# Later variances and their power moved behind other work of the first batch; preparation ahead of turning in a batch's first block

### What is the reference?

```python
def _layernorm(x, axis=-1, eps=1e-05):
    m = jnp.mean(x, axis=axis, keepdims=True)
    v = jnp.var(x, axis=axis, keepdims=True)
    return (x - m) / jnp.sqrt(v + eps)

# x, ctx_1024: (4, 256, 128) float32; 16 heads of 8; 8 experts of width 256, the best 2 are used
def _L0_xattn_ref(query, key, value, Wq, bq, Wk, bk, Wv, bv, Er):
    ...
    q = (jnp.einsum('bsd,ed->bse', query, Wq) + bq).reshape(B, S, H, dh).transpose(0, 2, 1, 3)
    k = (jnp.einsum('bsd,ed->bse', key, Wk) + bk).reshape(B, S, H, dh).transpose(0, 2, 1, 3)
    v = (jnp.einsum('bsd,ed->bse', value, Wv) + bv).reshape(B, S, H, dh).transpose(0, 2, 1, 3)
    QEr = jnp.einsum('bhsd,ld->bhsl', q, Er_s)
    Srel = _skew(QEr)
    QK = jnp.einsum('bhsd,bhtd->bhst', q, k)
    attn = (QK + Srel) / math.sqrt(dh)
    causal = jnp.tril(jnp.ones((S, S), dtype=bool))
    attn = jnp.where(causal[None, None], attn, -jnp.inf)
    attn = jax.nn.softmax(attn, axis=-1)
    out = jnp.einsum('bhst,bhtd->bhsd', attn, v)
    ...

def _L0_ffn_ref(x, gate, W1, b1, W2, b2):
    raw_gate = jax.nn.softmax(jnp.einsum('btd,de->bte', x, gate), axis=-1)
    ...
    h = jax.nn.relu(jnp.einsum('btd,edh->beth', x, W1) + b1[None, :, None, :])
    expert_out = jnp.einsum('beth,ehd->betd', h, W2) + b2[None, :, None, :]
    out = jnp.einsum('bte,betd->btd', gate_topk, expert_out)
    return out

x = x + _L0_xattn_ref(_layernorm(x, axis=-1), ctx_1024, ctx_1024, ...)
x = x + _L0_ffn_ref(_layernorm(x, axis=-1), ...)
```

### What was edited?

Four things move, and nothing is computed otherwise. VectorE's variances of tiles 2 and 3 (batch 1) go behind the copies of K_LN_T in block 0, those of tiles 4 to 7 (batches 2 and 3) from block 2 to block 6. GpSimd's power for tiles 2 and 3 stays ahead of the expansions of batch 1, that for tiles 4 to 7 goes behind batch 1's expansions and heads. In blocks 8 and 16 TensorE does the preparation step (K_LN_T) before it turns the block before.

```diff
@@ -161,6 +161,7 @@
 FIRST_STEPS = (LN_T, Q, Q_T, KV, ROWS_0, ROWS_1, ROWS_2, ROWS_3)
 STEPS = (K_LN_T, V_Q, Q_T, ROWS_0, ROWS_1, ROWS_2, ROWS_3)
 ROWS_STEPS = (ROWS_0, ROWS_1, ROWS_2, ROWS_3)
+LATE_VARIANCES = 6
 DIAGONAL_AT = STEPS.index(Q_T)
 
 VALUES_T, LN2_T, GATE = range(3)
@@ -174,6 +175,7 @@
            if n // PER_BATCH + 1 < B and n % PER_BATCH < len(STEPS) else [] for n in range(BLOCKS)]
 
 
+PREP_FIRST = {PER_BATCH * _b for _b in range(1, B - 1)}
 VALUES_AT = {LAST_BLOCK[_u] + 2 - _u % 2 + LAG: _u for _u in range(TILES - 1)}
 TILE_AT = [[] for n in range(BLOCKS)]
 for _j in range(B):
@@ -531,10 +533,13 @@
             pool.wait_ge(heads0_ready, 1)
             expand(1)
             heads(0, 1)
-            for i, (u0, u1) in enumerate(((2, 4), (4, TILES))):
-                pool.wait_ge(var_ready, i + 2)
+            def first_power(i, u0, u1):
+
+                pool.wait_ge(var_ready, i + 1)
                 pool.tensor_tensor(rstd[:, u0:u1], var_eps[:, u0:u1], minus_half[:, u0:u1], ALU.pow
                                    ).then_inc(rstd_ready, 1)
+
+            first_power(1, 2, 4)
             for b in range(1, B):
                 expand(2 * b)
                 if b == 1:
@@ -544,6 +549,7 @@
                 expand(2 * b + 1)
                 if b == 1:
                     heads(1, 1)
+                    first_power(2, 4, TILES)
             power(B - 2)
             power(B - 1)
 
@@ -787,10 +793,14 @@
                     values(VALUES_AT[n])
                 if n == 0:
                     keep_clock(WARM[-1], sc[1])
+                if n in PREP_FIRST:
+                    for b, step in PREP_AT[n]:
+                        prep(b, step)
                 for m in TURN_AT[n]:
                     turn(m)
-                for b, step in PREP_AT[n]:
-                    prep(b, step)
+                if n not in PREP_FIRST:
+                    for b, step in PREP_AT[n]:
+                        prep(b, step)
                 for j, step, u in TILE_AT[n]:
                     tile(j, step, u)
                 if n in FFN_AFTER:
@@ -1173,15 +1183,16 @@
                 if n == 0:
                     second_half_rows(2)
                     second_half_rows(3)
-                    dve.wait_ge(rest_loaded, 32)
-                    variances(2, 4)
-                if n == 2:
-                    variances(4, TILES)
                 for m in TURN_AT[n]:
                     turned_out(m)
                 for b, step in PREP_AT[n]:
                     if step not in ROWS_STEPS:
                         prep_out(b, step)
+                if n == 0:
+                    dve.wait_ge(rest_loaded, 32)
+                    variances(2, 4)
+                if n == LATE_VARIANCES:
+                    variances(4, TILES)
                 for j, step, u in TILE_AT[n]:
                     tile_out(j, step, u)
                 for j, step, u in TILE_AT[n - 1]:
```

### What does the profiler show before the change?

How to read it: one execution, slowest core, us unless ns; L and a number is a source line. 1 busy time by engine, 2 the same in 40 slices (tenths; PEclk the granted TensorE clock), 3 DMA queues, 4 the chain that set the end, 5 groups by cost and what they waited for, 6 DMA issues and landing times.

```text
span 182.7 us, 4703 instructions
## 1 busy us (share of the span) xinstructions
PE 163.7 (90%) x1777; PEld 136.4 (75%) x1778; DVE 131.8 (72%) x403; ACT 103.9 (57%) x271; POOL 36.6 (20%) x36
## 2 busy tenths in 40 slices
PE   6777758899977999999998999997979999999993
PEld 3355647677866899987876899976858788999892
DVE  2499793548679777776699597675697774888974
ACT  2466347768329977426449885427457393454440
POOL 8159259930045000000063000000010000100000
PEclk9999699999999999999999999999999999999999
DMA  5979999999961149004321157006000000001000
GB/s 128 283 178 232 206 199 217 278 264 220 221 119 11 15 101 221 4 0 111 80 48 14 13 132 190 0 4 143 4 2 4 0 0 4 0 0 34 0 2 29
DMA packets 31014, 16.95 MB, mean 93 GB/s; under 512 B 15752, under 2 KB 29968, under 8 KB 30864
## 3 DMA queue, kind: packets, MB, share of 16 engines
q1 hardware_dynamic: 30400, 15.88, 41.4%
q10 hardware_dynamic: 592, 0.77, 1.5%
HBM read 6.49 MB, written 0.52 MB: 38 GB/s over the span
## 4 chain that ended last, share of the span: by engine, by line
PE 60%; DVE 16%; issue 7%; ACT 7%; POOL 5%; DMA 3%; SPq 0%; DVEq 0%; POOLq 0%
PE sc L747 16%; PE sc L734 14%; PE sc L647 10%; PE pt L677 8%; PE tile_ps L699 6%; ACT probs L877 4%; DVE probsT L1050 3%; DMA wqkv<-in_wqkv 3%; POOL q_mix L521 2%; PE prep_ps L606 2%; POOL q_expand L513 2%; DVE q_mix L1020 2%; DVE neg_max L1036 1%; DVE q_mix L1014 1%; ACT q_mix L845 1%
## 5 line engine op out<-in xcount | busy, mean ns | idle before, releaser
L877 ACT ACTIVATE probs<-sc,neg_max 128x32 f32<-128x32 f32 (+7 forms) x128 | 40.0, 376 | 33.4 <-DVE neg_max L1029 17.9
L647 PE MATMUL sc<-windows,q_mix 128*64 128x128 f32 (+7 forms) x512 | 41.8, 303 | 0.6 <-ACT q_mix L842 0.6
L901 ACT ACTIVATE hT<-sc,b_col 128x256 f32<-128x256 f32 x64 | 26.6, 470 | 22.7 <-PE sc L734 22.7
L747 PEld LDWEIGHTS sc<-w,hT 128*128 128x128 f32 x256 | 32.7, 191 | 2.6 <-ACT hT L901 0.7
L747 PE MATMUL sc<-w,hT 128*128 128x128 f32 x256 | 34.3, 277 | 0.2
L647 PEld LDWEIGHTS sc<-windows,q_mix 128*64 128x64 f32 x512 | 27.0, 139 | 8.8 <-issue 4.0
L734 PE MATMUL sc<-xn2T,w 128*128 128x256 f32 x128 | 32.4, 380 | 0.0
L1050 DVE COPY probsT<-pt 128x512 f32<-128x512 f32 (+3 forms) x45 | 22.3, 495 | 10.8 <-PE pt L677 10.4
L677 PE MATMUL pt<-wide,probs 128*128 128x128 f32 (+3 forms) x172 | 26.0, 283 | 4.3 <-ACT probs L877 3.2
L1136 DVE SCALAR_TENSOR_TENSOR x<-sc,gates,x 128x128 f32<-128x128 f32 x64 | 19.5, 346 | 12.6 <-PE sc L747 12.0
L513 POOL TENSOR_TENSOR q_expand<-q_sb,wide 128x512 f32<-128x512 f32 x14 | 15.4, 1122 | 51.8 <-DVE v_one L992 34.1
(11 more groups left out here) (106 smaller groups left out, 162.3 us busy)
## 6 DMA issues: line engine op xcount, KB each, us to landing
windows<-kT SPq DMA_DIRECT2D x8, 256.0 KB, 5.6
windows<-kT SPq DMA_DIRECT2D x8, 224.0 KB, 4.9
windows<-kT SPq DMA_DIRECT2D x8, 192.0 KB, 4.7
windows<-in_er SPq DMA_DIRECT2D x2, 672.0 KB, 9.5
windows<-kT SPq DMA_DIRECT2D x8, 160.0 KB, 4.2
windows<-kT SPq DMA_DIRECT2D x8, 128.0 KB, 3.5
w<-in_w SPq DMA_DIRECT2D x1, 1024.0 KB, 10.2
windows<-kT SPq DMA_DIRECT2D x8, 96.0 KB, 2.6
```

Of the source, the lines that this page charges most:

```text
L647: pe.matmul(sc[n % 2][HP * half:HP * (half + 1), g, 0:keys], q_mix[:, b % 2, half, s, group, :, :].rearrange("p h r -> p (h r)"), windows[ ...
L747: mm = pe.matmul(o_ps(b, i % 2)[:, s, :], hT[:, i % HT_BUFS, c, s * P:(s + 1) * P], w2[:, 2 * e + c, :], start=(c == 0), stop=(c == 1))
L877: last = act.activation(probs[:, n % 3, g * pitch(n):g * pitch(n) + keys], sc[n % 2][:, g, 0:keys], ACT.Exp, bias=neg_max[:, n % 4, g:g + 1])
L901: last = act.activation(hT[:, i % HT_BUFS, c, :], h_ps(b, i % 2)[:, c, :], ACT.Relu, bias=b1_col[:, 2 * e + c:2 * e + c + 1])
```

### How long did it take before?

| | before |
|---|---|
| time, median of 2 runs | 184.12 us (183.92 to 184.32) |
| the profiled execution | 184.53 us, span 182.7 us |
| TensorE matmul busy | 163.7 us, 90% of the span |
| VectorE busy | 131.8 us, 72% |
| ScalarE busy | 103.9 us, 57% |
| GpSimd busy | 36.6 us, 20% |

### What happened to the run time?

Run time went down by 2.9%.

The changed kernel takes 179.09 us (median of 11 runs) against 184.19 us (10 runs of the kernel before beside it): ratio 0.9714, 95% interval 0.9686 to 0.9742, so 2.9% faster, about 5.1 us by the medians (5.3 by the ratio). The profiled execution took 179.21 us with a span of 177.2 us, 5.5 us under the span of before. A few executions on the chips were disturbed (2% and more above the rest); the ratios are of the undisturbed ones.

A forecast was written before the change was run, and what follows sets the result against it. In blocks 0 to 5 chains through VectorE and GpSimd, not TensorE, bound the kernel. Gains of 3.2 to 4, 0.3 to 0.6 and 0.4 to 0.8 sum to 3.9 to 5.4 us; low end: 180.0 us, range 178.6 to 182.0.

The forecast's parts named there:

- The main cause: Blocks 2 to 4: GpSimd expands batch 1's queries over 4 us earlier than 25.88, removing TensorE's waits of 2.88 and 0.68 us.
- VectorE's share: Blocks 0 to 3: VectorE, then the limit, has queries and values ready near 21.4 us instead of 22.16.
- the 1.51 us of the last small operation: Block 0: variances of tiles 2 and 3 precede the K_LN_T copies, their last operation takes 1.51 us; TensorE idles 1.76.
- The step that was undersized: Block 4: its scores start at 24.7 to 25.5 us, 3.2 to 4 us earlier.
- The 0.3 to 0.6 us for the second wait on GpSimd: After block 4's scores: TensorE's 0.68 us wait for GpSimd's next expansion goes, worth 0.3 to 0.6 us more.
- The rival, key transfers that come too late: Blocks 5 to 7: keys arrive too late, most gain is given back, time about 183 us; no separate chance given.
- Blocks 8 and 16: 0.2 to 0.4 us each: Blocks 8 and 16: preparation fills TensorE's 0.45 us wait for the exponents, worth 0.2 to 0.4 us each.

### Why was the prediction right, and what it missed?

The forecast was 180.0 us within 178.6 to 182.0, faster by over 2%; the kernel took 179.09 us against 184.19.

**The main cause was named and is shown.** It is GpSimd's in-order stream: the expansion of batch 1's queries stood behind the power for tiles 4 to 7, which batch 1 does not need, and that power waited for variances that VectorE finished only at 24.82 us, in block 2. GpSimd started expanding at 25.88 us before and at 21.16 after, and TensorE's wait of 2.88 us for it went. With the power moved alone, and VectorE's order untouched, the kernel took 181.06 us, ratio 0.9875: 2.3 of the 5.1 us, the largest single part and not quite half. With the variances of tiles 4 to 7 moved as well it took 180.10 us, 3.3 us faster.

**VectorE's share.** The forecast had VectorE as the limit after that and put values and queries ready near 21.4 us; they were ready at 21.08. Moving only the variances of tiles 2 and 3 behind the copies that block 1's preparation waits for gave ratio 0.9938, 1.1 us, since the wait for GpSimd stayed. In the whole change the same move is worth about 1.3 us (5.1 less 3.3 less 0.44 for TensorE's order), which these intervals do not tell from 1.1. The forecast took the 1.51 us of the last small operation among those variances as its cost; 0.17 us is its cost, and the rest was standing still until a GpSimd operation ended (last section).

**The step that was undersized: block 4's scores at 24.7 to 25.5 us, 3.2 to 4 us earlier.** They started at 23.96, 4.7 us earlier (4.82 counted from block 1). The sum took the profiled timeline of before as the order's own cost, but part of it was clock. In that execution TensorE was granted 0.62 in 20 to 24 us, and from block 1's scores (16.57 us) to the first turning of what GpSimd had expanded (28.11) it took 11.54 us; an execution of the same kernel with full clock up to that point took 10.28 (16.04 to 26.32). So an estimated 1.26 us of the lead is clock: at equal clock block 4 came some 3.6 us earlier, inside the forecast's 3.2 to 4, and of the lead of 4.35 us at block 8 some 3.09 is order. The clock cost its time through the same chain: TensorE's slow scores of block 2 made VectorE wait 0.70 us for them, the variances of tiles 4 to 7 behind that ended 8.25 us after block 1 instead of 6.99, and GpSimd waited for those.

**How much of the 5.1 us is clock** is an estimate, since no run held the clock and changed the order. The 9 executions of the changed kernel that count had a mean granted clock of 0.996 or more; of 15 further ones of the kernel before 13 had 0.991 or less. The two at 1.0 took 182.69 and 181.65 us, near 182.2, against a median of 183.4 us for all 15; on the same chip the changed kernel with only the old order in blocks 8 and 16 took 178.87 and 179.37 us at 0.997 or more. That is some 3.1 us at equal clock, 3.5 with the 0.44 us of that order, and leaves 1.3 to 1.6 of the 5.1 us to the clock. With the power moved, alone or with the later variances, the executions at 0.988 to 0.990 (179.60 to 181.20 us) were no slower than those at 1.0 (180.10 to 181.26): this fits the chain just told, since GpSimd's expansion no longer waits for those variances. So a part of what the power's move gained, 2.3 us by the times, is probably protection from the clock: with both at full clock its lead at block 8 is an estimated 1.5 us of the 3.09. The forecast named no clock. Order alone is worth some 3.5 us, under the 3.9 to 5.4 us of its sum, so that the time came out below 180.0 and not above it is luck in this respect.

**The 0.3 to 0.6 us for the second wait on GpSimd.** The wait of 0.68 us went in the changed kernel, but not because GpSimd was early: its next expansion ended at 29.47 us (27.38 + 2.09), and TensorE was late by the new wait ahead of block 5. In the three variants that had neither that new wait nor the lower clock in block 4 the second wait stayed: 0.44 us with the power alone moved, 0.42 with the variances of tiles 4 to 7 too, 0.67 in the changed kernel once its new wait was removed. GpSimd's heads of 3.97 us and its expansion of 2.09 follow one another, and they are the next limit.

**The rival, key transfers that come too late, was real but small.** The forecast priced it at nearly all of the gain, 183 us. Block 5's keys landed at 27.5 us and its scores started at 27.64, after a wait of 1.26 us. The lead fell from 4.82 us at block 4 to 3.49 at block 5 and was 4.35 again at block 6, since TensorE no longer waited for GpSimd there. With block 5's transfers queued ahead of the windows of blocks 6 and 7, the wait of 1.26 us went and 0.45 us were left at block 6: that is what the rival cost.

**Blocks 8 and 16: 0.2 to 0.4 us each.** Both together are worth 0.44 us: 0.48 in block 8, of which 0.1 is lost by block 10, and 0.44 in block 16, of which 0.40 is lost by block 18. The forecast of 0.4 to 0.8 holds at its low end.

**Not forecast: 0.93 us of the difference of the two profiles is chance.** TensorE stood still for 1.02 us in block 10 in the first profile of before; a second profile of the same kernel, and all of the experiments, have none. So the lead of 5.66 us at block 31 is 3.09 (order, by block 8) + 1.26 (clock) + 0.38 (net of block 8's order, by block 11) + 0.93 (that standstill); block 16's order adds nothing by block 31.

### What carries over to other kernels?

Before work is moved off an engine, look at what stands behind it in the engine's own order: an idle engine whose next instruction waits for something not yet needed holds everything behind it, and a move of one instruction of 1 us gave 2.3 us here, part of it probably because a slow stretch of TensorE no longer reached GpSimd through VectorE. Take two profiles of the kernel before when idle stretches lie near the place of the change: two executions differed in where the granted clock fell and by a standstill of 1 us. Expect the second limit to come up as soon as the first goes, here block 5's transfers and GpSimd's own chain.

### What did the hardware show?

- A small VectorE operation stood still until GpSimd was done. The last operation of the variances takes 0.17 us with GpSimd idle (on 128 x 4 values, and on 128 x 2 in the run with only the variances of tiles 2 and 3 moved), but 1.51 on 128 x 2 values in block 0 before, starting at 17.07 and ending at 18.58 us, where GpSimd's q_mix ends at 18.56 (13.99 + 4.57):

```profile
13.99 4.57 POOL L521 TENSOR_TENSOR q_mix<-qT,wide 64x1024 f32<-64x1024 f32 x2
...
24.65 0.17 DVE L1149 TENSOR_SCALAR var_eps<-mean_var 128x4 f32<-128x4 f32 x1
```

  In the second profile of before:

```profile
13.46 4.57 POOL L521 TENSOR_TENSOR q_mix<-qT,wide 64x1024 f32<-64x1024 f32 x2
...
16.55 1.51 DVE L1149 TENSOR_SCALAR var_eps<-mean_var 128x2 f32<-128x2 f32 x1
```

  These end at 18.03 (GpSimd) and 18.06 us (VectorE). In the changed kernel it starts at 18.31 and ends at 18.70, GpSimd's at 18.67. With the power alone moved, the one on 128 x 4 values fell under GpSimd's expansion and took 0.51 us, ending at 24.07 with the expansion's 24.04. The batch-norm operations right before it (0.49 and 0.25 us) and copies out of PSUM did not wait. The Trainium skill, page "VectorE: DVE Perf Modes", section "Mode 2×_2P — use both read ports for one tensor", says that a float32 operation of tensor and scalar between SBUF tensors takes both read ports; and its page "SBUF — State Buffer", section "SBUF: two separate sides", says that GpSimd and such an operation exclude each other for a whole instruction. By that rule the move also takes 1.1 us of blocking (1.51 - 0.39) off VectorE; these traces agree.
- The same kernel was granted 0.62 in 20 to 24 us in one execution and 1.00 there, then 0.50 in 28 to 32 us, in another. The Trainium skill, page "TensorE: Matmul & The Clock Gate", section "What's actually happening", says of the rise to full clock at a kernel's start that its place varies between runs of one kernel. That is the rise; here it is a later fall whose place varied between two executions.
- A wait of 1.26 us whose releaser the profile gives as "issue" ended 0.1 us after the awaited keys had landed (27.5 us, scores from 27.64) and was gone when the transfers in the queue were reordered: a wait for transfers can stand under that name.
